# Four cross-attention and feed-forward layers on one core: the order of the opening's loads and refining, and where the last layer keeps its product

**Profile.** One profiled execution on the slowest core, in us unless ns is written; L12 is line 12 of the kernel. 1 busy time (PEld: TensorE's weight loads), 2 busy tenths in 40 slices (PEclk: granted clock), 3 DMA queues, 4 the chain that ended last, 5 costly groups with the idle time before them and its releaser, 6 DMA issues.

```text
span 903.9 us, 10008 instructions
## 1 busy us (share of the span) xinstructions
PE 661.5 (73%) x2926; PEld 402.9 (45%) x2926; DVE 600.6 (66%) x1429; ACT 297.5 (33%) x547; POOL 306.7 (34%) x602
## 2 busy tenths in 40 slices
PE   5558754665656999988389894137878788898996
PEld 4323322343434666546144342014334556666774
DVE  7555666998854345447755555765557797997976
ACT  2125232221120333523104342011445545444553
POOL 8101221345551211115414342241022454554543
PEclk8559677678677899979659897555889999999999
DMA  8656221000013242200504521021510132232432
GB/s 243 149 126 174 50 66 27 0 1 0 1 36 91 68 127 51 69 19 1 169 6 140 142 55 42 0 81 39 168 49 4 48 95 95 77 116 74 132 97 69
DMA packets 67990, 67.72 MB, mean 75 GB/s; under 512 B 25119, under 2 KB 48223, under 8 KB 67552
## 3 DMA queue, kind: packets, MB, share of 16 engines
q1 hardware_dynamic: 66976, 65.85, 26.5%
q10 hardware_dynamic: 960, 1.23, 0.4%
HBM read 50.29 MB, written 17.60 MB: 75 GB/s over the span
## 4 chain that ended last, share of the span: by engine, by line
PE 42%; DVE 29%; issue 10%; DMA 7%; POOL 6%; ACT 3%; SPq 2%; POOLq 0%; DVEq 0%; ACTq 0%
PE ps L1392 6%; PE ps L1440 6%; PE ps L1420 5%; POOL sg L608 5%; DVE mraw L1048 4%; DVE xn L921 3%; DMA QG<-q_parts 2%; PE ps L1356 2%; DVE st L907 2%; PE ps L1578 2%; PE ps L1373 2%; PE ps L1569 2%; DMA q_parts<-loT 2%; PE ps L1616 1%; PE ps L1617 1%
## 5 line engine op out<-in xcount | busy, mean ns | idle before, releaser
L1048 DVE TENSOR_REDUCE mraw<-ps 128x4 f32<-128x308 f32 x256 | 116.1, 476 | 105.5 <-PE ps L1392 44.4
L682 ACT ACTIVATE PT<-ps 110x512 f32<-110x512 f32 x192 | 111.6, 596 | 183.1 <-PE ps L1420 91.1
L1392 PE MATMUL ps<-KG,QG 98*128 98x308 f32 x256 | 111.8, 475 | 51.3 <-DVE mraw L1048 30.1
L608 POOL TENSOR_TENSOR sg<-sg,cb 128x512 f32<-128x512 f32 x64 | 88.6, 1386 | 84.7 <-ACT sg L802 80.4
L1420 PE MATMUL ps<-QG,KG 128*110 128x512 f32 x192 | 96.8, 519 | 17.5 <-DMA QG<-mT 12.3
L1392 PEld LDWEIGHTS ps<-KG,QG 98*128 98x128 f32 x256 | 60.9, 243 | 101.2 <-DVE mraw L1048 65.7
L537 POOL TENSOR_TENSOR nt<-nhv,rs 128x4 f32<-128x4 f32 (+1 forms) x102 | 25.1, 246 | 184.9 <-DVE rs L914 179.1
L1233 DVE TENSOR_TENSOR loT<-hc,hiT 128x512 fp32r<-128x512 f32 x72 | 80.6, 1119 | 0.7 <-ACT hiT L786 0.6
L1440 PE MATMUL ps<-PT,VN 128*18 128x512 f32 x512 | 75.1, 661 | 0.0
L786 ACT ACTIVATE hiT<-hc 128x512 fp32r<-128x512 f32 x72 | 45.5, 632 | 87.1 <-DVE hc L1246 51.8
L481 POOL CAST mhl<-mraw 128x64 fp32r<-128x64 f32 x16 | 4.8, 301 | 197.9 <-DVE mraw L1048 186.8
(11 more groups left out here) (255 smaller groups left out, 1432.2 us busy)
## 6 DMA issues: line engine op xcount, KB each, us to landing
cb<-c_parts SPq DMA_DIRECT2D x64, 256.0 KB, 3.2
QG<-q_parts SPq DMA_DIRECT2D x48, 256.0 KB, 3.9
KG<-k_parts SPq DMA_DIRECT2D x48, 154.0 KB, 3.0
q_parts<-hiT SPq DMA_DIRECT2D x16, 256.0 KB, 2.3
q_parts<-loT SPq DMA_DIRECT2D x16, 256.0 KB, 2.1
k_parts<-kmH SPq DMA_DIRECT2D x16, 154.0 KB, 2.4
k_parts<-kmL SPq DMA_DIRECT2D x16, 154.0 KB, 2.5
VN<-v_parts SPq DMA_DIRECT2D x16, 144.0 KB, 2.6
```

The costliest lines, as they stand in the source:

```text
L608: pool.tensor_tensor(sg[:, n % 2, :], sg[:, n % 2, :], cb[:, k % CRING, :], ALU.mult).then_inc(sc_done, 1)
L682: act.activation(PT[0:w, q % PTR, :], ps[0:w, 4 + q % 2, :], ACT.Exp, scale=SCALE[l]).then_inc(exp_done, 1)
L1048: dve.tensor_reduce(mraw[:, n % 2, i, g * HG:(g + 1) * HG], ps[:, u % 2, 0:GK].rearrange("p (h k) -> p h k", k=K), AX_X, ALU.max).then_inc ...
L1392: ins = pe.matmul(o, QG[0:KS, n % 3, g, q], KG[0:KS, n % 3, g, :], start=True, stop=l not in (1, 2))
```

**Timings so far.**

- time before, median of 3: 904.48 us (901.93 to 909.58)
- the profiled execution: 905.73 us, span 903.9 us
- busy: PE, DVE: 661.5 us (73%), 600.6 us (66%)
- busy: ACT, POOL: 297.5 us (33%), 306.7 us (34%)
- chain that ended last, by engine: PE 42%, DVE 29%, issue 10%, DMA 7%, POOL 6%, ACT 3%, SPq 2%
- granted clock of TensorE, 700 to 904 us: 1.00 of full speed in all slices but 820 to 840 us (0.91) and 880 to 904 us (0.99)

**Computes.**

```python
x = x + tanh(g_xattn[0]) * L0_xattn(layernorm(x), ctx)   # Wq, Wk, Wv, Wo with biases
x = x + tanh(g_ffn[0])   * L0_ffn(layernorm(x))          # FP4 fake quantisation
...                                                      # layers 1 and 2
x = x + tanh(g_xattn[3]) * L3_xattn(layernorm(x), ctx)
h = layernorm(x)
x = x + tanh(g_ffn[3])   * L3_ffn(h)

def L3_ffn(x):
    topk_idx, tw = route(x)      # sigmoid scores, 2 of 4 groups, 4 of 16 experts
    combine = (one_hot(topk_idx, 16) * tw[..., None]).sum(1)
    h = einsum('td,edf->etf', x, gate_w)
    u = einsum('td,edf->etf', x, up_w)
    y = einsum('etf,efd->etd', silu(h) * u, down_w)
    routed = einsum('etd,te->td', y, combine)
    sh = silu(x @ sh_gate_w) * (x @ sh_up_w) @ sh_down_w     # two shared experts
    return routed + sh
```

**Change tried.** At the beginning, VectorE itself refines the reciprocal root of the first batch (`refine_first`) and normalises it ahead of keys and values; GpSimd makes the key rows of two batches ahead of the other three batches' refining; ScalarE issues the transfers of the first two batches' query parts and of the first layer's values; layer 0's feed-forward weights and the constant rows of `KG` are issued later; the keys and values of layer 2 are computed later.

In the last layer, the product is written back over the up values in PSUM, in three up banks in turn (`up_bank`), and its halves `hH` and `hL` are read from there and get three buffers, as `sg` does. The sums of four batches take turns in two banks (`sum_bank`), so the steps run batches 0 and 1, then 2 and 3, and every turned result goes through bank 7. The high and low halves of the inputs of batches 0 and 1 are made in the last attention batch; the first routing weights are turned at step 0. The positions of the threaded work move.

The diff, cut (left out: moved memory gaps, the helper `values_out` moved without change to where two engines can use it, and renamed uses):

```diff
@@ -51,22 +51,25 @@
 KS = 98
 
 SHARED = [NE, NE + 1]
-STEPS = [(b, e) for b in (0, 1) for e in SHARED] + [(0, e) for e in range(NE)] + [(2, e) for e in SHARED] \
-    + [(1, e) for e in range(NE)] + [(3, e) for e in SHARED] + [(b, e) for b in (2, 3) for e in range(NE)]
+STEPS = [(b, e) for b in (0, 1) for e in SHARED] + [(b, e) for b in (0, 1) for e in range(NE)] \
+    + [(b, e) for b in (2, 3) for e in SHARED + list(range(NE))]
 NS = len(STEPS)
 ROUTE_PARTS = 11
 CRING = 4
 
 
-WEIGHTS_AT = {16: 1, 34: 2, 50: 3}
-RESULT_AT = {24: 0, 42: 1, 60: 2}
-RESIDUAL_AT = {26: 0, 44: 1, 62: 2}
-ROUTE_AT = {3 + p: (1, p) for p in range(ROUTE_PARTS)} | {17 + p: (2, p) for p in range(ROUTE_PARTS)} \
-    | {32 + p: (3, p) for p in range(ROUTE_PARTS)}
-LATE_IN, LATE_OUT, LATE_Y, LATE_X = 0, 1, 2, 5
-INPUT_AT = {2: 2, 10: 3}
-ROUTER_AT = 13
+WEIGHTS_AT = {0: 0, 15: 1, 31: 2, 50: 3}
+RESULT_AT = {24: 0, 40: 1, 58: 2}
+RESIDUAL_AT = {26: 0, 42: 1, 60: 2}
+ROUTE_AT = {1 + p: (1, p) for p in range(ROUTE_PARTS)} | {15 + p + p // 2: (2, p) for p in range(ROUTE_PARTS)} \
+    | {31 + p + p // 2: (3, p) for p in range(ROUTE_PARTS)}
+LATE_IN, LATE_OUT, LATE_Y, LATE_X = 0, 2, 3, 6
+INPUT_AT = {7: 2, 9: 3}
+ROUTER_AT = 12
 DLAG = 3
+
+def up_bank(n): return 2 + (n + 2) % 3
+def sum_bank(b): return 5 + b % 2
 EPS = 1e-5
 EXP_BITS = 0x7F800000
 RSQRT_GUESS = float(0x5F3759DF)
...
@@ -162,18 +165,20 @@
 
         with ExitStack() as lent:
             QG = lent.enter_context(nc.sbuf_tensor("QG", [P, 3, G, S], F32R))
-        hi3 = sb("hi3", [P, B, S], F32R)
-        lo3 = sb("lo3", [P, B, S], F32R)
+        hi3 = sb("hi3", [P, 2, S], F32R)
+        lo3 = sb("lo3", [P, 2, S], F32R)
         cb = sb("cb", [P, CRING, S])
+        sb("gapq", [P, 2048])
         with ExitStack() as lent:
             KG = lent.enter_context(nc.sbuf_tensor("KG", [P, 3, G, GK], F32R))
-        sb("gap", [P, 3696])
+        hH = sb("hH", [P, 3, S], F32R)
+        hL = sb("hL", [P, 3, S], F32R)
+        sb("gap", [P, 624])
         with ExitStack() as lent:
             PT = lent.enter_context(nc.sbuf_tensor("PT", [P, PTR, S], F32))
-        sg = sb("sg", [P, 2, S])
-        hc = sb("hc", [P, 3, S])
-        hH, hL, y_sb = hiT, loT, o_sb
-        sb("gap3", [P, PTR - 5, S])
+        sg = sb("sg", [P, 3, S])
+        y_sb = o_sb
+        sb("gap3", [P, PTR - 3, S])
         h1 = PT
         VN = sb("VN", [P, 3, NV, VC])
 
...
@@ -304,14 +322,12 @@
             kst = qh[0:32, :, :, :].rearrange("p a b c -> p (a b c)")[:, 0:G * GK]
             sp.dma_start(kst, a["kinit"].rearrange("p g k -> p (g k)")).then_inc(ld_neg, 16)
             sp.dma_start(wp[:, 3:11, :], a["wp"][:, 3:11, :]).then_inc(ld_w2, 16)
-            sp.wait_ge(ld_neg, 16)
-            for r in range(3):
-                sp.dma_start(KG[96:P, r, :, :].rearrange("p g k -> p (g k)").bitcast(F32), kst).then_inc(neg_in, 16)
-            for w in range(2):
-                sp.dma_start(wst[:, w, 0:2, :], a["wgu"][w, 0:256, :].rearrange("(c p) k -> p c k", p=P)).then_inc(ld_ffn, 16)
-                sp.wait_ge(const_set, 3)
-                sp.dma_start(wst[0:96, w, 2, :], a["wgu"][w, 256:352, :]).then_inc(ld_ffn, 16)
-            sp.dma_start(wst[:, 2, :, :].rearrange("p c k -> p (c k)")[:, 0:FI], a["wd"]).then_inc(ld_ffn, 16)
+
+            def ffn0_weights():
+                for w in range(2):
+                    sp.dma_start(wst[:, w, 0:2, :], a["wgu"][w, 0:256, :].rearrange("(c p) k -> p c k", p=P)).then_inc(ld_ffn, 16)
+                    sp.dma_start(wst[0:96, w, 2, :], a["wgu"][w, 256:352, :]).then_inc(ld_ffn, 16)
+                sp.dma_start(wst[:, 2, :, :].rearrange("p c k -> p (c k)")[:, 0:FI], a["wd"]).then_inc(ld_ffn, 16)
 
             def keys_out(n):
                 sp.wait_ge(km_ready, n + 1)
...
@@ -343,10 +349,11 @@
                 sp.dma_start(VN[:, n % 3, :, :].rearrange("p c d -> p (c d)"), v_parts[n // B, :, n % B]).then_inc(vn_in[n % 3], 16)
 
             def queries_in(n):
-                sp.wait_ge(q_hi, n + 1)
-                sp.dma_start(q_parts[n, 0], hiT[:, n % 2, :].bitcast(F32)).then_inc(q_out[n % 2], 16)
-                sp.wait_ge(q_lo, n + 1)
-                sp.dma_start(q_parts[n, 1], loT[:, n % 2, :].bitcast(F32)).then_inc(q_out[n % 2], 16)
+                if n >= 2:
+                    sp.wait_ge(q_hi, n + 1)
+                    sp.dma_start(q_parts[n, 0], hiT[:, n % 2, :].bitcast(F32)).then_inc(q_out[n % 2], 16)
+                    sp.wait_ge(q_lo, n + 1)
+                    sp.dma_start(q_parts[n, 1], loT[:, n % 2, :].bitcast(F32)).then_inc(q_out[n % 2], 16)
                 if n >= 3:
                     sp.wait_ge(st_ps, NCH * (n - 2))
                 sp.wait_ge(q_out[n % 2], 32 * (n // 2 + 1))
...
@@ -377,15 +384,18 @@
             sp.wait_ge(const_set, 3)
             next_mask(0)
             keys_out(0)
+            keys_out(1)
+            sp.wait_ge(ld_neg, 16)
+            for r in range(3):
+                sp.dma_start(KG[96:P, r, :, :].rearrange("p g k -> p (g k)").bitcast(F32), kst).then_inc(neg_in, 16)
             keys_in(0)
             queries_in(0)
-            keys_out(1)
             keys_in(1)
+            ffn0_weights()
             queries_in(1)
-            values_out(0)
             values_in(0)
+            values_in(1)
             maxima_in(0)
-            values_in(1)
             keys_out(2)
             keys_in(2)
             values_in(2)
...
@@ -450,16 +460,8 @@
             pool.memset(m1s[:, :], 0.0).then_inc(const_set, 1)
             pool.memset(PT[:, :, :], 0.0).then_inc(const_set, 1)
             pool.wait_ge(const_set, 3)
-            pool.memset(QG[96:P, 1:3, :, :].bitcast(F32), 1.0).then_inc(const_set, 1)
+            pool.memset(QG[96:P, 2, :, :].bitcast(F32), 1.0).then_inc(const_set, 1)
             pool.wait_ge(const_set, 4)
-            pool.wait_ge(ld_const, 16)
-            for w in range(3):
-                last = pool.tensor_tensor(
-                    l2w[:, w, :].rearrange("p (h e) -> p h e", e=DH),
-                    l2rep[:, w:w + 1, :].to_broadcast([P, H, DH]),
-                    headsel[:, :].unsqueeze(2).to_broadcast([P, H, DH]), ALU.mult)
-            last.then_inc(l2w_ready, 1)
-            pool.wait_ge(l2w_ready, 1)
 
             def key_rows(n):
                 l, b = n // B, n % B
...
@@ -543,10 +546,15 @@
                 ins.then_inc(rstd_ready, nb)
 
             pool.wait_ge(ld_const, 16)
-            refine(0)
             key_rows(0)
+            key_rows(1)
+            for w in range(3):
+                last = pool.tensor_tensor(
+                    l2w[:, w, :].rearrange("p (h e) -> p h e", e=DH),
+                    l2rep[:, w:w + 1, :].to_broadcast([P, H, DH]),
+                    headsel[:, :].unsqueeze(2).to_broadcast([P, H, DH]), ALU.mult)
+            last.then_inc(l2w_ready, 1)
             refine(1, 3)
-            key_rows(1)
             pool.wait_ge(ld_ident, 16)
             pool.tensor_copy(identb[:, :], ident[:, :]).then_inc(const_set, 1)
             key_rows(2)
...
@@ -605,7 +613,7 @@
                             k = b * NE + e
                             pool.wait_ge(s3_done, n + 1)
                             pool.wait_ge(cb_in[k % CRING], 16 * (k // CRING + 1))
-                            pool.tensor_tensor(sg[:, n % 2, :], sg[:, n % 2, :], cb[:, k % CRING, :], ALU.mult).then_inc(sc_done, 1)
+                            pool.tensor_tensor(sg[:, n % 3, :], sg[:, n % 3, :], cb[:, k % CRING, :], ALU.mult).then_inc(sc_done, 1)
 
 
         @block.scalar
...
@@ -623,16 +631,14 @@
                 act.activation(dst, ps[0:K, 6 + l % 2, :].rearrange("p (b d) -> p b d", b=B), ACT.Identity).then_inc(v_evac, 1)
 
             act.wait_ge(ld_const, 16)
+            act.activation(tg[:, :], gates, ACT.Tanh).then_inc(tg_ready, 1)
             kv_out(0)
             act.dma_start(rows[:, :, :], a["rows"].partition_broadcast(P)).then_inc(ld_rows, 16)
             act.dma_start(v_parts[0], a["vn"].unsqueeze(1).to_broadcast([P, B, NV * VC])).then_inc(v_fill[0], 16)
             kv_out(1)
-            kv_out(2)
 
             def xT_out(t, b):
                 act.wait_ge(xT_ps, nT(t, b) + 1)
...
@@ -648,6 +654,12 @@
             def ffn_input_out(b, bank):
                 act.wait_ge(xT_ps, nT(7, b) + 1)
                 act.activation(xnT[:, b, :], ps[:, bank, :], ACT.Copy).then_inc(xT_ready, 1)
+
+            def input_high(b):
+                act.wait_ge(xT_ready, nT(7, b) + 1)
+                if b < 2:
+                    act.wait_ge(q_out[b], 16 * N)
+                act.activation(in_of(b)[0], xnT[:, b, :], ACT.Copy).then_inc(hi3_ready, 1)
 
             def router_out(ts, bank):
                 act.wait_ge(rt_ps, ts.stop // TPB)
...
@@ -665,6 +677,12 @@
                     if n >= 2:
                         act.wait_ge(q_out[n % 2], 32 * (n // 2))
                     act.activation(hiT[:, n % 2, :], ps[:, 2, :], ACT.Identity, bias=bq[:, l:l + 1]).then_inc(q_hi, 1)
```

(174 more changed lines are left out.)

24 lines of the change are left out of this document (7 added, 17 removed).

**After the run.** The kernel now needs 2.6% less time.

The changed kernel takes 880.11 us (median of 4 runs, 878.89 to 883.10), the kernel before 906.48 us (901.93 to 909.58) beside it. The ratio is 0.9741 with a 95% interval of 0.9710 to 0.9772, so 2.6% less time. The profiled executions have spans of 876.8 and 903.9 us.

The account below looks back on a forecast made before the run. It took a serial chain to bound the opening and TensorE, at 2.1 us a step, to bound the last layer's gain. 904.5 - 10 (opening) - 14 (last layer) - 2 (input halves) = 878.5; predicted 879 us, range 866 to 895.

Parts of the forecast that it names:

- the opening's first term: Opening: first score product 5 us earlier and maxima sent another 7 us earlier, 12 us together.
- The 14 us: Last layer: gain counted for the product kept in PSUM, with the third buffers and earlier stores.
- the forecast's own bounds: Last layer: TensorE allows 2.1 us a step, 152 us for 72 steps of some 195; about half the rest stays.
- The price of the low half: Last layer: with the product in PSUM the low half should take about 685 ns, down from 1119 ns.
- The step on why: Last layer: low half takes 1119 ns with both inputs in SBUF; a PSUM input saves 31 us of VectorE work.
- The 2 us for the input halves: Last layer: gain counted for taking the making of input halves into the attention.
- another 7 us: Opening: the maxima are sent when they are ready instead of behind the values on SyncE's queue, 7 us earlier.
- the 10 us counted in the end: Opening: what stays of the 12 us after some is lost again to the queries of batch 2.
- The other side: Last layer: product written into PSUM takes 1119 ns, not 685; about 915 us; slower by over 1% given 0.04.

Follow-up runs that it names:

- The opening alone: The kernel before with only the opening's edits, the last layer untouched: 895.41 us against 903.86 us, ratio 0.9913.

**Why the prediction was right.**

The forecast was 879 us in a range of 866 to 895 and a gain by over 1%; measured were 880.11 us and a gain of 2.6%. The sum was right, while some of its terms were not: the opening's first term was too large, and the last layer's was not derived from its own bounds.

**The main cause.** The larger part of the gain comes from VectorE's low-half subtraction in the last layer, which no longer collides with GpSimd's multiply. Before, both its inputs lay in SBUF; alone it took 681 ns, but the 42 of 72 that started during a multiply ended 0.55 us after the multiply's end and took 1432 ns, which makes the mean of 1119 ns. With the product in PSUM it takes 680 to 693 ns always. With the product put back into SBUF, the up bank released at the product and everything else of the change kept, the kernel took 895.6 us against the changed kernel's 880.1: 15.5 us more by the medians, 14.2 by the ratios to the kernel before, and 14.1 in the last layer of the traces, of which a lower granted clock can explain 3.4 at most. With GpSimd's multiply cut to 8 of 512 columns, the low half took 682 ns in either place, and the two places of the product gave 867.1 and 867.0 us. So the collision carries these 14 to 15 us; a cost of the place by itself is not seen, though TensorE, the limit of both kernels with the cut multiply, could hide a small one. GpSimd's own multiply is part of the collision: it took 1414 ns with the product in SBUF and 1310 in PSUM, as it waits in turn where the low half starts first.

**The last layer, forecast 14 us and 2 us for the input halves made earlier: right in sum, in part by luck.** From the last attention exponential to the end the trace has 201.9 us before and 186.1 after, 15.8 us less. The 14 us did not follow from the forecast's own bounds: with 152 us of pure steps in 195, of which about half of the rest stays, some 21 us would have been gained. The price of the low half was forecast at 685 ns and measured at 681. The step on why was incomplete: the prediction laid the 1119 ns to both inputs being in SBUF, but that instruction takes 681 ns too when GpSimd is idle. It also gave part of the 14 us to the third buffers and the earlier stores. With the product in SBUF and those kept, the stretch took 200.2 to 203.1 us against 201.9 before, so without the product's place they gained almost nothing together, or a few us if the lower clock of those runs is allowed for. It is a sum of two signs: with 200.2 us, steps 60 to 66 took 4.2 us less than before, and the way to step 60 took 2.9 us more. Which edit lost there wasn't isolated. Turning and adding the third batch's result two steps later cost 1.1 us, which is within the spread of the runs. The 2 us for the input halves aren't shown either: VectorE's first product of the layer came 4.8 us behind the last exponential instead of 8.2, but that of step 4 came 20.9 us behind it against 21.0, as other work that had to be done moved in between.

**The opening, forecast 12 us at the first turned product and 10 in the end: the first was mis-sized, the second came out near.** The first score product came 4.25 us earlier (5 forecast). The maxima were forecast to go when ready, another 7 us; they went out 3.25 us after they were ready. SyncE's queue no longer issued the six value writes, but it still waited for them to land at 41.8 us: ScalarE reached them only at 29.07 us, behind the second batch's query parts, took 7.4 us to issue them, and the last took 6.15 us to land. So the first turned product came 7.2 us earlier, not 12. With the six writes issued by SyncE again that product came at 50.2 us; the kernel took 884.0 us, which its interval does not part from 880.1. The opening alone took 895.4 us against 903.9 us, a gain of 0.6 to 1.2%, and was 10.05 us ahead at the last exponential. So the 10 us counted in the end fit, though not by the path that the forecast gave: it had 12 us of which 2 are lost, and the trace has 7.2 us that grew.

**What stays open.** The lead grew from 7.2 us at the first turned product to 11.4 us at the last exponential of the attention, over work that the change leaves nearly as it was. The opening alone showed the same, 6.0 us and then 10.05. Part of it is spread between traces: seven traces with the same opening and the values on ScalarE had that exponential at 690.3 to 696.3 us, two with the old opening at 702.0 and 705.1. The means, 692.9 and 703.5, are 10.6 us apart. From the first turned product to that exponential the two took 647.8 and 650.6 us and the seven 643.6 to 649.1, so the ranges overlap. Whether the lead grows for a reason wasn't tried. Open too is what made the larger part of the 4.6 us that steps 60 to 66 of the last layer gained: with the third result two steps later again, 2.0 of them went.

**The other side, slower to about 915 us because the product written into PSUM costs as much as the low half did: did not come.** The product took 698 ns where 1119 would have been needed.

**What to carry to other kernels.**

- When a VectorE instruction of one fixed shape spreads widely (here 672 to 1792 ns), lay its rows against GpSimd's before counting it as work. A slope on the overlap (0.89 us for each us here) tells that they collide; sorting the rows by which of the two started first tells how: here the low half that started second ended 0.55 us after the multiply, each time. Keeping one of its two inputs in PSUM took the collision away for 13 ns more on the instruction that writes there.
- A variant that takes away the neighbour's work in both places of the data tells a collision from every other side of the place, where undoing the placement alone can't.
- Handing transfers to another queue frees the first only if it does not wait for their landing next; look for what it waits for, not for what it issues.

**What the runs showed of the hardware.**

- The collision works both ways, and the one that starts second waits. GpSimd's multiply took 1310 ns in the mean with the product in PSUM, 1386 before and 1409 to 1414 with the product back in SBUF; its least is 1262 ns before and 1266 after. In the kernel before, the 6 multiplies that started while a low half ran took 1.65 us in the mean and the other 58 took 1.36; each us of the low half that was left added 1.02 us. With the product back in SBUF those that started second took 1.56 and 1.71 us. With it in PSUM 30 multiplies started during a low half and took 1.30 us, the others 1.32. The page's row before:

```profile
L608 POOL TENSOR_TENSOR sg<-sg,cb 128x512 f32<-128x512 f32 x64 | 88.6, 1386 | 84.7 <-ACT sg L802 80.4
```

- ScalarE's copy of 128x512 took 598 ns from PSUM and 630 to 632 from SBUF.
- Issuing six strided writes held ScalarE's queue for 7.4 us and SyncE's for 6.3 us, 0.8 to 2.5 us each, where a plain transfer took 0.33 to 0.39 us.
